# Feed-forward: the first tile's x turned inside cross-attention's last sums; the last tile summed chunk by chunk, the gates' chunk first, and stored in halves

## The edit

Four transposes at a time of the feed-forward's first tile are put behind the sums of tiles 5 and 6 in cross-attention; ScalarE's copies of them stand ahead of its casts of weight chunks 3 and 4, VectorE's subtractions behind its additions of tiles 6 and 7. Around them the row statistics for the feed-forward's first two tiles move behind other work, and the split of the experts' matrix moves into the first feed-forward tile. The last tile is summed one column chunk after the other over all k; its experts' products go chunk by chunk, each with a count of its own, and the normalised rows are written and stored in two halves, one from ScalarE's queue and one from SyncE's.

```diff
# cross_attend, TensorE
+            def turn_next(r):
+                pe.wait_ge(raw_rows["normed"][0], 1)
+                pe.wait_ge(s_copied[r], XPAIRS * HALVES + CR)
+                for k in range(TPB):
+                    last = nc.tensor.transpose(s_ps[r][:, k * P:(k + 1) * P], raw_rows["x"][:, 0, (4 * r + k) * P:(4 * r + k + 1) * P], c.ident[:])
+                last.then_inc(ahead["x_turned"][0], 1)
...
                         turn_x(hf + 1, t)
+                    elif t in AHEAD:                     # AHEAD = (5, 6)
+                        turn_next(AHEAD.index(t))
# cross_attend, ScalarE
-                    if last and hf:
-                        for s in range(2):
-                            root_rows(act, raw_rows, c.eps, 0, s)
...
                     split_p(n, 0)
+                    if last and hf:
+                        for s in range(2):
+                            root_rows(act, raw_rows, c.eps, 0, s)
...
                     for k in range(KD):
+                        if k in (W6_POOL, W6_POOL + 1):  # W6_POOL = 3
+                            r = k - W6_POOL
+                            act.wait_ge(ahead["x_turned"][0], r + 1 + CR)
+                            nc.scalar.copy(next_rows(0, r), s_ps[r][:]).then_inc(ahead["x_hi"][0], 1)
                         act.wait_ge(wf_loaded[k // 2], 32)
                         nc.scalar.copy(w6[0][:, k, :], w6_raw[:, k, :]).then_inc(wf_hi, 1)
# cross_attend, VectorE
-                        if last and hf:
+                        if last and hf and b == 0:
                             measure_rows(dve, raw_rows, 0, b)
...
                     invert(n, 1)
                     split_p(n, 0)
+                    if last and hf:
+                        measure_rows(dve, raw_rows, 0, 1)
...
                     add(XPAIRS * hf + XPAIRS - 1, t)
                     if hf + 1 < HALVES:
                         split_x(hf + 1, t)
+                    elif t - 1 in AHEAD:
+                        r = AHEAD.index(t - 1)
+                        dve.wait_ge(ahead["x_hi"][0], r + 1)
+                        nc.vector.tensor_tensor(next_rows(1, r), s_ps[r][:], next_rows(0, r), ALU.subtract).then_inc(ahead["x_split"][0], 1)
# feed_forward, SyncE
+            sp.wait_ge(finished[1], NT // 2 + 1)
+            sp.dma_start(out[(NT - 1) * P:NT * P, D // 2:D], z[:, 1, D // 2:D]).then_inc(stored[1], 16)
+            sp.wait_ge(stored[1], 16 * NT // 2 + 32)
# feed_forward, TensorE
+            def project_chunk(i, s, j, k):
+                at, wide = FCH[j]
+                for n, (hx, hw_) in enumerate(SPLIT3):
+                    last = nc.tensor.matmul(ps[:, s, j, 0:wide], xT[hx][:, s, k, :], w[hw_][:, k, at:at + wide],
+                                            start=(k == 0 and n == 0), stop=(j == 0 and k == KD - 1 and n == 2))
+                if j == 0 and k == KD - 1:
+                    last.then_inc(summed[s], 1)
+
+            def last_step(i, s):
+                pe.wait_ge(x_split[s], 2 * i + 2)
+                pe.wait_ge(added[s], i + CR)
+                for j in range(len(FCH)):
+                    for k in range(KD):
+                        project_chunk(i, s, j, k)
+                        if j == 0 and k == LAST_TURN:    # LAST_TURN = 6
+                            turn_h(*after(i, s, -1))
+                        if j == 1 and k == 0:
+                            experts(*after(i, s, -1))
...
+            def last_experts(i, s):
+                pe.wait_ge(h_split[s], i + 1)
+                for j, (at, wide) in list(enumerate(FCH))[1:] + [(0, FCH[0])]:
+                    for n, (hh, hb) in enumerate(SPLIT3):
+                        if j:
+                            last = nc.tensor.matmul(ps[:, s, j, 0:wide], hwT[hh][:, s, :], eb[hb][:, at - BASE0:at - BASE0 + wide], start=False, stop=n == 2)
+                        else:
+                            last = nc.tensor.matmul(h_ps[:, P:P + FQ], hwT[hh][:, s, :], eb[hb][:, 0:FQ], start=n == 0, stop=n == 2)
+                    last.then_inc(pieces, 1)
+
-            for r in range(2):
-                turn_x(0, 0, r)
             tiles(pe, step)
             turn_h(NT // 2 - 1, 1)
-            experts(NT // 2 - 1, 1)
+            last_experts(NT // 2 - 1, 1)
# feed_forward, ScalarE
-            for r in range(2):
-                split_x(0, 0, r)
...
             root(NT // 2 - 1, 1)
-            store(NT // 2 - 1, 1)
-            for s in range(2):
-                act.wait_ge(stored[s], 16 * NT // 2 + 16)
+            act.wait_ge(finished[1], NT // 2)
+            act.dma_start(out[(NT - 1) * P:NT * P, 0:D // 2], z[:, 1, 0:D // 2]).then_inc(stored[1], 16)
+            act.wait_ge(stored[0], 16 * NT // 2 + 16)
+            act.wait_ge(stored[1], 16 * NT // 2 + 32)
# feed_forward, VectorE
                 if left:
                     split_x(*after(i, s, 1), 1)
+                if first(i, s):
+                    dve.wait_ge(e_hi, 1)
+                    nc.vector.tensor_tensor(eb[1][:], eb_raw[:], eb[0][:], ALU.subtract).then_inc(e_split, 1)
...
-            for r in range(2):
-                split_x(0, 0, r)
             for k in range(W6_POOL, KD):
                 nc.vector.tensor_tensor(w[1][:, k, :], w6_raw[:, k, :], w[0][:, k, :], ALU.subtract).then_inc(w6_ready, 1)
-            dve.wait_ge(e_hi, 1)
-            nc.vector.tensor_tensor(eb[1][:], eb_raw[:], eb[0][:], ALU.subtract).then_inc(e_split, 1)
             dve.wait_ge(b_loaded, 32)
             nc.vector.tensor_scalar(nthr[:, 1:2], nthr[:, 0:1], -1.0, None, ALU.mult).then_inc(negated, 1)
             tiles(dve, step)
-            split_h(NT // 2 - 1, 1)
-            finish(NT // 2 - 1, 1)
-            normalise(NT // 2 - 1, 1)
+            def last_tile(i, s):
+                split_h(i, s)
+                dve.wait_ge(x_based[s], i + 1 + CR)
+                dve.wait_ge(stored[s], 16 * i + 16)
+                nc.vector.tensor_tensor(y[:, s, 0:FQ], ps[:, s, 0, BASE0:FC0], x_b[:, s, 0:FQ], ALU.add).then_inc(based[s], 1)
+                for j, (at, wide) in list(enumerate(FCH))[1:]:
+                    o = slice(at - BASE0, at - BASE0 + wide)
+                    dve.wait_ge(pieces, j)
+                    nc.vector.tensor_tensor(y[:, s, o], ps[:, s, j, 0:wide], x_b[:, s, o], ALU.add).then_inc(based[s], 1)
+                dve.wait_ge(based[s], i + 3)
+                nc.vector.bn_stats(stats[:, s, 1, :], y[:, s, BANK:D])
+                dve.wait_ge(pieces, 3)
+                nc.vector.tensor_tensor(y[:, s, 0:FQ], h_ps[:, P:P + FQ], y[:, s, 0:FQ], ALU.add).then_inc(added[s], 1)
+                dve.wait_ge(added[s], i + 1 + CR)
+                nc.vector.bn_stats(stats[:, s, 0, :], y[:, s, 0:BANK]).then_inc(measured[s], 1)
+                dve.wait_ge(measured[s], 2 * i + 1)
+                nc.vector.memset(cell[:, s:s + 1], 0.0)
+                nc.vector.bn_aggr(agg[:, s], stats[:, s]).then_inc(measured[s], 1)
+                dve.wait_ge(rooted[s], i + 1)
+                nc.vector.reciprocal(rstd[:, s:s + 1], std[:, s:s + 1]).then_inc(inverted[s], 1)
+                dve.wait_ge(inverted[s], i + 1)
+                for half in range(2):
+                    o = slice(half * D // 2, (half + 1) * D // 2)
+                    nc.vector.tensor_scalar(z[:, s, o], y[:, s, o], agg[:, s, 0:1], rstd[:, s:s + 1], ALU.subtract, ALU.mult).then_inc(finished[s], 1)
+
+            last_tile(NT // 2 - 1, 1)
```

More of the change, by code:

```diff
@@ L1042, in project_out_and_context, with make_x2_turned, cross_attend @@
         return project_sync, project_gpsimd, project_tensor, project_scalar, project_vector
-def cross_attend(nc, c, x1, x1_bo, wqT, wo, kvT, qbias, x2, acc, raw_rows, x_first, xT, wq_raw, wq_loaded, w6, w6_raw, wf, w6_ready):
+def make_x2_turned(nc, c, ctx):
+    with ExitStack() as place:
+        place.enter_context(nc.sbuf_tensor("x2T_front", [P, 5 * D], F32))
+        ahead = {"xT": [place.enter_context(nc.sbuf_tensor(f"x2T{n}", [P, 2, KD, P], F32R)) for n in ("h", "l")]}
+    for n, credit in (("x_turned", 1), ("x_hi", 0), ("x_split", 0)):
+        ahead[n] = [c.semaphore(f"p6_{n}{s}", credit) for s in range(2)]
+    return ahead
+def cross_attend(nc, c, x1, x1_bo, wqT, wo, kvT, qbias, x2, acc, raw_rows, x_first, xT, wq_raw, wq_loaded, w6, w6_raw, wf, w6_ready, ahead):
     HL = HT * P
@@ L1106, in cross_attend @@
         first = lambda pr: isinstance(pr, int) and pr == 0
+        next_rows = lambda part, r: ahead["xT"][part][:, 0, 4 * r:4 * r + 4, :].rearrange("p k t -> p (k t)")
+        AHEAD = (5, 6)
         @block.sync
@@ L1480, with feed_forward @@
 W6_POOL = 3
-def feed_forward(nc, c, x2, acc, raw_rows, w6, w6_raw, w6_ready, b_base, b_thr, lora_b, out):
+LAST_TURN = 6
+def feed_forward(nc, c, x2, acc, raw_rows, w6, w6_raw, w6_ready, b_base, b_thr, lora_b, out, ahead):
     with ExitStack() as ctx:
@@ L1496, in feed_forward @@
         x_in, x_b = raw_rows["x"], sb("x2_b", [P, 2, D])
```

(14 more changed lines are left out.)

## What the kernel has to compute

```python
def _layernorm(x, axis=-1, eps=1e-05):
    m = jnp.mean(x, axis=axis, keepdims=True)
    v = jnp.var(x, axis=axis, keepdims=True)
    return (x - m) / jnp.sqrt(v + eps)

def _L0_ffn_ref(x, W_base, b_base, W_gate, W_thr, b_thr, A, B):
    base = jnp.einsum('bsd,od->bso', x, W_base) + b_base
    xf = x.reshape(-1, D)
    gate_logits = jax.nn.softmax(xf @ W_gate.T, axis=-1)
    thresholds = jax.nn.sigmoid(xf @ W_thr.T + b_thr) * (1.0 / 8.0)
    adapted = gate_logits - thresholds
    weights = adapted * (adapted >= 0)
    wsum = jnp.sum(weights, axis=-1, keepdims=True)
    weights = weights / jnp.where(wsum == 0, 1, wsum)
    h = jnp.einsum('nd,erd->ner', xf, A)
    moe = jnp.einsum('ner,ne,eor->no', h, weights, B) * 2.0
    return base + moe.reshape(base.shape)

x = _layernorm(x + self_attention(x))
x = _layernorm(x + cross_attention(x, ctx))
x = _layernorm(x + _L0_ffn_ref(x, ...))
```

## The kernel as it stood

| what | us |
|---|---|
| median of three runs | 2257.2 |
| the profiled execution's own time | 2257.31 |
| its span | 2255.6 |
| TensorE busy, share of the span | 2198.7, 97% |
| last matmul of cross-attention ends | 1991.1 |
| TensorE busy in 1991 to 1999 (granted clock) | 4.05 of 8 (0.84) |
| TensorE busy in 2011 to 2216 (granted clock) | 205.00 of 205 (1.00) |
| the last tile's 72 matmuls | 2225.0 to 2239.3 |
| experts of the tile before it, nine matmuls | 2234.83 to 2236.41 |
| experts of the last tile, nine matmuls | 2244.74 to 2247.67 |
| TensorE busy in 2236 to 2256 (granted clock) | 6.98 of 20 (0.66) |
| last store issued | 2252.46 |

### Its profile

One profiled execution on the slowest core, in us unless ns is written; L12 is line 12 of the kernel. 1 busy time (PEld: TensorE's weight loads), 2 busy tenths in 40 slices (PEclk: granted clock), 3 DMA queues, 4 the chain that ended last, 5 costly groups with the idle time before them and its releaser, 6 DMA issues. The chain is left out here.

```text
span 2255.6 us, 39284 instructions
## 1 busy us (share of the span) xinstructions
PE 2198.7 (97%) x12424; PEld 1887.3 (84%) x12424; DVE 1654.7 (73%) x2955; ACT 1094.6 (49%) x2426; POOL 972.6 (43%) x1098
## 2 busy tenths in 40 slices
PE   8999999999999899989999999989999999989997
PEld 7888788888888788988888888878888888879997
DVE  4865499999999644447777777777777777876664
ACT  4211199999999300354444443444444443344342
POOL 4464278888888766212222222212222222232221
PEclk9999989999999999999999999999999999999998
DMA  5444245444444263732122212263122221132111
GB/s 189 150 138 128 94 123 148 119 110 110 109 110 104 96 235 139 261 131 75 57 74 74 74 58 73 75 224 112 57 73 74 74 74 56 61 118 74 74 65 47
DMA packets 132795, 239.06 MB, mean 106 GB/s; under 512 B 49408, under 2 KB 58624, under 8 KB 132736
## 3 DMA queue, kind: packets, MB, share of 16 engines
q1 hardware_dynamic: 126400, 215.22, 30.6%
q10 hardware_dynamic: 6336, 23.07, 2.5%
HBM read 164.82 MB, written 52.43 MB: 96 GB/s over the span
## 5 line engine op out<-in xcount | busy, mean ns | idle before, releaser
L674 POOL TENSOR_TENSOR probs<-probs,share 128x128 f32<-128x128 f32 (+3 forms) x512 | 355.6, 725 | 69.3 <-DVE share L632 69.3
L1391 DVE TENSOR_TENSOR acc<-o_ps,acc 128x512 f32<-128x512 f32 x504 | 334.6, 686 | 67.0 <-PE o_ps L1225 59.5
L1467 POOL TENSOR_TENSOR xp<-xp,xshare 128x512 f32<-128x512 f32 x64 | 66.9, 1046 | 686.4 <-DVE xshare L1380 686.4
L1299 ACT CAST uh<-gu_ps 64x512 fp32r<-64x512 f32 x256 | 148.7, 581 | 296.7 <-PE gu_ps L1185 293.6
L570 ACT ACTIVATE probs<-sc,low 128x128 f32<-128x128 f32 (+3 forms) x512 | 285.6, 605 | 0.0
L1366 DVE TENSOR_TENSOR ul<-gu_ps,uh 64x512 fp32r<-64x512 f32 x256 | 176.2, 688 | 73.0 <-ACT uh L1299 71.2
L636 DVE TENSOR_TENSOR pTl<-tp,pTh 128x512 fp32r<-128x512 f32 (+1 forms) x256 | 208.7, 816 | 7.9 <-ACT pTh L575 2.6
L1195 PE MATMUL s_ps<-x1Th,gh 128*128 128x512 f32 x512 | 206.3, 403 | 2.3 <-DVE x1Tl L1397 2.3
L1225 PE MATMUL o_ps<-uh,xpTh 128*128 128x512 f32 x504 | 206.1, 409 | 2.2 <-DVE acc L1391 2.2
L1195 PE MATMUL s_ps<-x1Tl,gh 128*128 128x512 f32 x512 | 203.2, 397 | 0.0
L1195 PE MATMUL s_ps<-x1Th,gl 128*128 128x512 f32 x512 | 202.4, 395 | 0.0
(11 more groups left out here) (230 smaller groups left out, 5492.4 us busy)
## 6 DMA issues: line engine op xcount, KB each, us to landing
wq_raw<-in_wqT_dram SPq DMA_DIRECT2D x32, 1024.0 KB, 4.9
xwo_raw<-in_xa_wo_dram SPq DMA_DIRECT2D x32, 1024.0 KB, 4.9
qT<-qs SPq DMA_DIRECT2D x384, 64.0 KB, 1.8
x_raw<-in_xT_dram SPq DMA_DIRECT2D x32, 256.0 KB, 3.1
qs<-qk_hi SPq DMA_DIRECT2D x32, 256.0 KB, 2.0
qs<-qk_lo SPq DMA_DIRECT2D x32, 256.0 KB, 2.0
rest<-both SPq DMA_DIRECT2D x64, 128.0 KB, 2.2
attended<-both SPq DMA_DIRECT2D x64, 128.0 KB, 2.3
```

Of the source, the lines that this page charges most:

```text
L674: nc.gpsimd.tensor_tensor(s, s, share[:, j, q:q + 1].to_broadcast([P, PW[q]]), ALU.mult).then_inc(shared, 1)
L1391: nc.vector.tensor_tensor(a, sum_bank(n, t, j), a, ALU.add).then_inc(added[j], 1)
```

## Timing with the edit

New time over old: 0.9963, so close to no change.

The changed kernel takes 2248.06 us (median of 6 runs, 2247.87 to 2250.59) against 2257.34 us before (6 runs beside it). The ratio is 0.9963 with a 95% interval of 0.9951 to 0.9974, that is 8.4 us less (5.9 to 11.1) by the ratio; the medians alone are 9.3 us apart. The profiled execution took 2247.92 us, its span is 2246.1 us, and TensorE is busy for 2195.7 us of it, 98%.

A forecast was written before the change was run, and what follows sets the result against it. TensorE has no idle time from 2011 to 2216 us, so only the feed-forward's two ends can gain: 0.6 and 0.8 us at the start, 7.8 net at the end, together 9.2, giving 2248.0 us, likely 2245.8 to 2251.8.

The forecast's parts named there:

- The gates of the last tile worked off while its other two chunks are summed, and ScalarE's store of the tile before off the path: End of the feed-forward: 3.6 us of gates go behind the other two chunks, and ScalarE's 0.8 us goes too.
- The last tile's experts at the full clock, and additions and statistics under them: Last tile: experts take about 1.4 us instead of 2.9, saving 1.5; additions and half the statistics under them save 1.0.
- The last store in halves: End of the last tile: halves overlap normalising with storing, 256 KB lands in about 2.0 us against 3.1, saving 1.4.
- The opening of the feed-forward: Start: ScalarE's casts and copies last to about 1995.4 us, the block opens at about 1995.7, saving 0.6 us.
- Tile 1's wait for the split of its x: Start: the 1.01 us wait mostly goes, as the experts' matrix split no longer stands ahead, saving 0.8 us.
- Inside the last tile's sums, the experts of the tile before wait for their split: Last tile: the earlier experts may wait 0.5 us for their split, counted against the gain.
- The feared fall of the clock: Last tile: a stall drops TensorE's clock, some 45 matmuls take 0.15 us more each; with later opening, about 2257 us.

## Looking back

### Why the time fell, and where the prediction's sum was right and wrong

The main cause is the order of the last tile's chunks. With the gates' chunk summed first, VectorE and ScalarE worked off the gates while TensorE summed the two other chunks, and were done at 2235.52 us, 1.5 us before the last sum ended. With the gates' chunk put last, and all else of the change kept, the kernel took 2254.97 us against 2248.06, and its trace was 5.4 us longer, counted from four transposes in cross-attention's last pair of heads that lie ahead of all that the change moves (the common point of what follows; the profiled executions reach it up to 1.4 us apart, these two among them, which is about the rest of the 6.9 us between the medians). That is most of the 8.3 us that the change saves by the traces from that point (8.4 us by the ratio of the runs).

Point by point, the differences of the traces before and after:

- **The gates of the last tile worked off while its other two chunks are summed, and ScalarE's store of the tile before off the path**: foreseen 3.6 and 0.8 us. From the last sum to the experts it was 5.13 us and is 0.79: 4.34 us.
- **The last tile's experts at the full clock, and additions and statistics under them**: foreseen 1.5 and 1.0 us. Together the stretch fell from 6.88 to 4.51 us: 2.37 us. The split between the two is the other way round: with the gates' chunk last, where the experts run at the low clock (granted clock 0.50, the 1.2 GHz level) but chunk by chunk, it was 5.47 us, so the clock was worth 0.96 us and the chunks 1.41. That the sum came so close, 2.5 foreseen, is luck in part. The experts' matmuls alone did shorten from 2.93 to 1.68 us, but VectorE starts its additions after the first three, and only those three are on the path.
- **The last store in halves**: foreseen 1.4 us, measured 0.24 between the two traces, and 0.1 to 0.2 with one store put back. This is the term that was mis-sized. The sum set a landing time of 2.0 us for 256 KB against 3.1 us for 512 KB; but 3.1 was the way from the issue to the end of the span, and the landing of 512 KB was 2.7 us in the view of DMA issues, from which the 2.0 came. The halves landed in 2.1 and 2.3 us, and from the second half's issue to the end of the span it was 2.7 us against 3.1. And two instructions of 512 columns take 1.00 us where one of 1024 takes 0.81, so that the second half, which sets the end, is issued 1.03 us after the start against 0.84. The Trainium skill ("DMA: Bandwidth & Descriptors", Anatomy of one DMA — SWDGE (gpsimd) path) says of transfers issued through GpSimd that each has a fixed part of about 2.0 us, most of it the confirmation of the write, and a part that scales with its bytes. These stores were issued by ScalarE and SyncE, and the trace agrees in kind only: 256 KB took 2.1 to 2.3 us and 512 KB 2.7, so half the bytes saved 0.4 to 0.6 us.
- **The opening of the feed-forward**: foreseen that the copies of x, put ahead of ScalarE's last five casts, hold the feed-forward's block until about 1995.7 us, so that only 0.6 us of some 4 is won. ScalarE waited for 5.6 us, and from the common point the first projection (the product of x with the weights) came 0.54 us sooner. Two small misses cancel in that: the sum compared the block's opening with the start of the first projection, which comes 0.28 us later, and the block opened 0.2 us earlier than foreseen, counted from the common point. With the copies put behind all the casts it came another 2.14 us sooner, and the trace was shorter by as much (2.10 us; 1.4 us by the medians, where the intervals overlap): the hold was the cause. In absolute time the block opened at 1994.27, since this execution was 1.24 us ahead at the common point and the moved row statistics let the last sums start 0.28 us sooner.
- **Tile 1's wait for the split of its x**: foreseen 0.8 us, since the 1.2 us split of the experts' matrix no longer stands ahead of it; measured 1.18, as the wait of 1.01 us vanished whole. VectorE's five splits of weight chunks ahead of it also took 6.49 us in place of 8.67; no run separates the two.
- **Inside the last tile's sums, the experts of the tile before wait for their split**: foreseen 0.5 us lost; the last tile's 72 matmuls and what lies between them took 14.90 us against 14.47, 0.43 us. The feared fall of the clock there did not come: the granted clock was 1.00 from 2226 to 2237 us.

The sum foreseen was 9.2 us, the traces from the common point give 8.3. The medians, 9.3 us apart, hide the missing 0.9, so that it is luck that the foreseen 2248.0 us met the median of 2248.06 so closely; the interval of the runs, 5.9 to 11.1 us, holds both. With the new last tile alone, and the start left as it was, the kernel took 2251.36 us, so the end brings some 6 us (6.5 by the traces) and the start the rest.

### What to carry to other kernels

A last tile has nothing behind which to hide its tail, so sum first the columns from which the longest chain starts, and let the others cover it; look in the trace that the chain ends before the sums do. Work for the next block that waits for another engine must not stand in front of work that the block's opening needs: set it behind, where its inputs are ready anyway. Halving a last store pays only by what the second half's issue and landing save, and that is small where landing hardly shrinks with the bytes (2.3 us against 2.7 here).

### What was not expected of the hardware

TensorE's slow first matmuls hardly depended on how long it had been idle just before. The first 18 matmuls of the feed-forward's sums take 4.83 us before (1.4 us idle, transposes ahead of it), 4.82 after (4.0 us idle), 4.81 with ScalarE's copies put behind its casts (1.9 us idle), and 5.07 with the new last tile alone, where the clock had fallen already under the second four transposes; 18 take 3.17 us at the full clock. With the copies behind the casts the first matmuls ran at the full clock, which fell only then (the lines have the stretch, its length, busy time of PE, PEld, DVE, ACT and POOL, granted clock, DMA share, GB/s):

```profile
1993.00:1994.00 1.00, 0.29 (x2) 0.32 (x3) 0.68 (x2) 0.00 (x0) 0.00 (x0) 1.00 0.00 0
1994.00:1995.00 1.00, 1.00 (x7) 1.00 (x6) 1.00 (x2) 0.00 (x0) 0.00 (x0) 0.83 0.52 156
1995.00:1996.00 1.00, 1.00 (x5) 1.00 (x5) 1.00 (x1) 0.00 (x0) 0.00 (x0) 0.50 1.18 287
```

And code that was not changed showed both levels: after the same wait of 1.82 us in cross-attention's last pair the granted clock stayed at 1.00 in the profiled execution of the kernel before, and fell (0.83 over 8 us) in that of the kernel with the new last tile alone, whose last sums of cross-attention ended 0.6 us later, counted from the common point.

One of VectorE's splits took far longer beside an addition on GpSimd. In the kernel before, GpSimd added `b_base` from 1997.17 to 1999.80 us, and the split that VectorE began at 1997.47 took 3.55 us, where the other four took 1.36; with the new last tile alone the longest took 3.54. In the kernel after, the addition began at 1999.99, beside the last of the five splits: none took more than 1.37 us, and the addition took 3.08 us in place of 2.63. No run moved the addition alone, so it is not shown that the addition is the cause.
